# A normalised-graph network with an eigendecomposition inside: a shorter refinement of the eigenvectors, a shorter reflection step, and layer-norm scales on GpSimd in two portions

**Trace summary.** The page is one execution under the profiler, slowest core; times in us unless marked ns, Lnnn a source line. Parts: engine busy times, 40 slices in busy tenths (PEclk is TensorE's granted clock), DMA queues, the critical chain, the costliest instruction groups (busy, mean ns, idle before and its releaser), DMA issues.

```text
span 1510.0 us, 22169 instructions
## 1 busy us (share of the span) xinstructions
PE 1105.1 (73%) x5407; PEld 673.1 (45%) x5407; DVE 1023.0 (68%) x4055; ACT 743.4 (49%) x2047; POOL 306.4 (20%) x1038
## 2 busy tenths in 40 slices
PE   3777777777542340158788568999999999479997
PEld 2444555555421130145453356444454444346665
DVE  7777887777779999855676744444434353757876
ACT  2444444444342436024466457775545554367775
POOL 4045555555346551000000000000011030000000
PEclk9999999999999995569998689999999999589999
DMA  5000000000110000000000000000000000000001
GB/s 143 1 1 1 1 1 1 1 2 1 22 31 1 1 0 1 1 0 0 0 0 0 0 0 0 0 0 0 1 0 0 0 1 0 0 8 21 28 21 36
DMA packets 16657, 12.33 MB, mean 8 GB/s; under 512 B 665, under 2 KB 14530, under 8 KB 16578
## 3 DMA queue, kind: packets, MB, share of 16 engines
q1 hardware_dynamic: 16578, 11.49, 2.7%
HBM read 7.23 MB, written 4.19 MB: 8 GB/s over the span
## 4 chain that ended last, share of the span: by engine, by line
PE 53%; DVE 32%; issue 6%; ACT 6%; DMA 1%; DVEq 1%; ACTq 0%; POOL 0%; POOLq 0%
PE P L1370 31%; PE P L704 10%; DVE scal L337 2%; ACT arena L656 2%; DVE arena L467 2%; PE P L1512 2%; DVE arena L521 2%; DVE arena L523 2%; DVE bst_all L922 1%; DVE arena L472 1%; DVE bcol L366 1%; ACT hb L1177 1%; DVE arena L465 1%; PE P L1505 1%; DVE arena L343 1%
## 5 line engine op out<-in xcount | busy, mean ns | idle before, releaser
L1370 PE MATMUL P<-arena,WT 128*128 (+2 forms) x792 | 329.0, 579 | 3.9 <-ACT L1263 2.9
L1370 PEld LDWEIGHTS P<-arena,WT 128*128 128x128 f32 x792 | 151.9, 192 | 181.0 <-issue 167.1
L704 PE MATMUL P<-arena 1*128 1x127 f32 (+62 forms) x504 | 163.0, 431 | 80.8 <-ACT arena L656 57.4
L1276 ACT ACTIVATE arena<-P,bl 128x512 f32<-128x512 f32 (+1 forms) x252 | 153.5, 636 | 139.0 <-PE P L1370 131.6
L704 PEld LDWEIGHTS P<-arena 1*128 1x128 f32 x504 | 124.1, 306 | 132.7 <-DVE arena L347 109.3
L911 POOL COPY arena<-arena 128x512 f32<-128x512 f32 x16 | 21.2, 1366 | 647.0 <-DVE arena L1101 555.2
L1090 DVE TENSOR_TENSOR arena<-arena 128x512 f32<-128x512 f32 (+1 forms) x36 | 22.0, 610 | 137.5 <-ACT arena L1276 137.5
L648 ACT ACTIVATE arena<-arena 1x127 f32<-1x127 f32 (+62 forms) x126 | 32.2, 256 | 154.9 <-DVE arena L358 144.6
L1177 ACT ACTIVATE hb<-xN,nmr,rsd 128x128 f32 (+1 forms) x192 | 78.6, 482 | 55.8 <-PE P L1370 46.9
L197 POOL TENSOR_SCALAR lf<-lf 1x1 f32<-1x1 f32 x210 | 86.1, 410 | 21.9
L704 PE MATMUL P<-arena,Ib 128*128 128x46 bf16 (+1 forms) x318 | 35.5, 273 | 64.0 <-ACT arena L678 63.4
(11 more groups left out here) (497 smaller groups left out, 2514.3 us busy)
## 6 DMA issues: line engine op xcount, KB each, us to landing
out_dram<-xN SPq DMA_DIRECT2D x16, 256.0 KB, 2.3
Wn<-in_L_gnn_Wih_dram SPq DMA_DIRECT2D x4, 256.0 KB, 2.9
Wn<-in_L_gnn_Whh_dram SPq DMA_DIRECT2D x4, 256.0 KB, 2.9
Wqkv<-in_L_gnn_W_dram SPq DMA_DIRECT2D x1, 192.0 KB, 3.6
W1n<-in_L_gnn_W_dram SPq DMA_DIRECT2D x1, 128.0 KB, 4.1
W2n<-in_L_gnn_W_dram SPq DMA_DIRECT2D x1, 128.0 KB, 3.9
Wg<-in_L_gnn_Wg_dram SPq DMA_DIRECT2D x2, 64.0 KB, 3.6
adj<-in_adj_dram SPq DMA_DIRECT2D x1, 64.0 KB, 1.8
```

The costliest lines, as they stand in the source:

```text
L704: def mm(o,l,r,start=True,stop=True): return t.matmul(o,lhsT=l,rhs=r,start=start,stop=stop)
L1276: act(s.gt[u][gate][:,0:cols],P[4*u+gate][:,0:cols],f,bias=s.bl[:,4*(p-1)+gate:4*(p-1)+gate+1]).then_inc(ev('lstm_gates'),1)
L1370: def mm(o,l,r,start=True,stop=True,**k): return t.matmul(o,lhsT=l,rhs=r,start=start,stop=stop,**k)
```

**Old kernel.**

| What | us |
|---|---|
| time, median of 3 runs (range) | 1511.3 (1510.47 to 1511.42) |
| time of the profiled execution | 1511.8 |
| its span | 1510.0 |
| TensorE busy | 1105.1 (73%) |
| VectorE busy | 1023.0 (68%) |
| ScalarE busy | 743.4 (49%) |
| GpSimd busy | 306.4 (20%) |

**Task.**

```python
h = relu(layernorm(x)); _, U = eigh(L_norm)      # L_norm: symmetric, 128x128, from adj
x = x + U @ (relu(U.T @ h @ W1 + b1) @ W2 + b2)  # layer 0, spectral
h = relu(layernorm(x))                           # layer 1, two batch norms
x = x + bn(relu(bn((A_hat @ h) @ W1.T + b1)) @ W2.T + b2)
h = relu(layernorm(x))                           # layer 2, convolutions, then LSTMs over
...                                              # windows of 1 to 4 nodes
h = relu(layernorm(x))                           # layer 3, attention with 4 heads
x = x + attention(h, W, adj)
```

**Modification.** Reflection step: one floor instruction is gone, the root has a bias instead; ScalarE scales the vector as soon as the reciprocal is there, without its first two elements, which VectorE scales after `Bv`; the column is a transpose and the row `b` a product of the columns that are left. Eigenvectors: squares go to ScalarE; two products and the masks of the eigenvalue differences go to GpSimd; the chain of seven sign steps becomes a maximum over weighted bounds; the refinement uses the eigenvalues at hand, so the differences are inverted once for both rounds and no new diagonals are taken. Layer norm: GpSimd works out all scales alone, with a power, for 12 groups and then for 4; ScalarE waits for the first 12 before the next layer's first groups, for the last 4 after some rounds, and VectorE copies the next layer's first product before the last two groups' statistics. The residual products go to banks 6 and 7.

```diff
         def hh_step(k):
...
-            floor=c.mark(ts(scal[:,4:5],scal[:,7:8],-1.0,-1e-30,ALU.mult,ALU.min))
-            c.wait(floor)
+            c.wait(signed[k])
             v.wait_ge(ev('column_norm'),k+1)
-            h=c.mark(ts(scal[:,2:3],scal[:,9:10],scal[:,3:4],scal[:,4:5],ALU.mult,ALU.add))
+            h=c.mark(stt(scal[:,2:3],scal[:,3:4],scal[:,9:10],scal[:,9:10],ALU.subtract,ALU.mult))
...
+            ts(v_row[:,k:k+2],u[:,k:k+2],scal[:,10:11],None,ALU.mult).then_inc(ev('v_scaled'),1)
+            if k>=LEAF_FROM: leaf_at(2*(k-LEAF_FROM))
             v.wait_ge(ev('Bv'),k+1)
...
-            a.wait_ge(ev('v_unscaled'),k+1)
-            a.activation(v_row[:,k:N],u[:,k:N],ACT.Copy,scale=scal[:,10:11]).then_inc(ev('v_scaled'),1)
+            a.wait_ge(ev('v_scale'),k+1)
+            a.activation(v_row[:,k+2:N],u[:,k+2:N],ACT.Copy,scale=scal[:,10:11]).then_inc(ev('v_scaled'),1)
...
-            mm(P[4][:,0:1],reflector(k),I[0:1,0:1]).then_inc(ev('column_psum'),1)
+            t.transpose(P[4][:,0:1],reflector(k),I[0:1,0:1]).then_inc(ev('column_psum'),1)
             t.wait_ge(ev('next_column'),k+1)
-            t.transpose(P[0][0:1,0:N],bcol[:,:],I[:,:]).then_inc(ev('row_b_psum'),1)
+            mm(P[0][0:1,k:N],bcol[:,:],I[:,k:N]).then_inc(ev('row_b_psum'),1)
...
-        for b in (0,2,4,6,1,5,3):
-            c(ts(sign[:,1:2],bound_u[:,b:b+1],sign[:,0:1],None,ALU.subtract))
-            c(stt(sign[:,0:1],sign[:,1:2],bound_weight[:,b:b+1],sign[:,0:1],ALU.mult,ALU.add))
+        c(stt(bound_weight[:,0:7],bound_weight[:,0:7],col[:,0:1],gate[:,:],ALU.is_gt,ALU.mult))
+        c(v.tensor_reduce(col[:,1:2],bound_weight[:,:],AX.X,ALU.max))
+        c(ts(bound_weight[:,:],bound_weight[:,:],col[:,1:2],None,ALU.is_equal))
+        c(ttr(bound_weight[:,:],bound_weight[:,:],bound_u[:,:],sign[:,0:1]))
...
         for q in range(2):
...
-            c(v.reciprocal(Y_work[:,:],Y_work[:,:]))
-            c(tt(G[:,:],G[:,:],Y_work[:,:],ALU.mult))
-            c(tt(G[:,:],G[:,:],choice[:,:],ALU.mult))
-            c(tt(tmp[:,:],tmp[:,:],inv_down[:,:],ALU.mult))
-            c(stt(G[:,:],tmp[:,:],0.5,G[:,:],ALU.mult,ALU.add))
+            v.wait_ge(ev('A_times_X'),2*q+1)
+            tt(A_X[:,:],P[3][:,0:N],tmp[:,:],ALU.subtract).then_inc(ev('W_ready'),1)
+            if q==0:
+                v.wait_ge(ev('eigen_from_gpsimd'),2)
+                c(v.reciprocal(inverse_gap[:,:],gap[:,:]))
+                c.mark(tt(inverse_gap[:,:],inverse_gap[:,:],far[:,:],ALU.mult))
+            v.wait_ge(ev('A_times_X'),2*q+2)
+            c(tt(G[:,:],P[2][:,0:N],half_near[:,:],ALU.mult))
+            half=c.mark(stt(G[:,:],I[:,:],0.5,G[:,:],ALU.mult,ALU.add))
+            v.wait_ge(ev('X_times_W'),q+1)
+            c(tt(tmp[:,:],P[1][:,0:N],inverse_gap[:,:],ALU.mult))
+            tt(G[:,:],tmp[:,:],G[:,:],ALU.add).then_inc(ev('correction'),1)
+            if q==0: net.input_scale(v,c)
...
+        for first,last in ((0,FIRST_GROUPS),(FIRST_GROUPS,NG)): net.gpsimd_scales(eng,2,first,last)
...
+  def gpsimd_scales(s,eng,k,first,last):
+    eng.wait_ge(ev('layer_stats'),(k-2)*NB+l)
+    e.mark(tt(d,me,mo,ALU.subtract))
+    e.mark(tt(a,me,mo,ALU.add))
+    e(tt(cc,M2e,M2o,ALU.add))
+    e.mark(tt(d,d,d,ALU.mult))
+    e(ts(cc,cc,1.0/N,1e-5,ALU.mult,ALU.add))
+    e(ts(d,d,0.25,None,ALU.mult))
+    e(tt(cc,cc,d,ALU.add))
+    e(tt(b_,cc,s.neghalf[:,0:1].broadcast_to([N,l-f]),ALU.pow))
+    e(tt(d,b_,b_,ALU.mult))
+    e(tt(d,d,cc,ALU.mult))
+    e(ts(d,d,-0.5,1.5,ALU.mult,ALU.add))
+    e.mark(ts(a,a,-0.5,None,ALU.mult))
+    e(tt(rsd,b_,d,ALU.mult))
+    tt(nmr,a,rsd,ALU.mult).then_inc(ev('layer_scale'),1)
...
+        if not more: copy_z('expand_',0)
         v.wait_ge(ev('spectral_x'),2*it+3)
         s.ln_stats(v,xN,2*it)
...
-    s.act_ln_sqrt(a,2)
+    s.first_scales(a,2)
...
-    with a.Fori(0,NP-1) as it: hidden_b(it,True)
+    with a.Fori(0,4) as it: hidden_b(it,True)
+    s.last_scales(a,2)
+    with a.Fori(4,NP-1) as it: hidden_b(it,True)
```

More of the change, by code:

```diff
@@ L37 @@
 REFLECTOR_MASK=12
+LEAF_SIGN=112
 class Chain:
@@ L110, in build @@
     Y_work=sb("Y_work",[N,N])
-    bound_u=sb("bound_u",[N,7])
-    bound_weight=sb("bound_weight",[N,7])
+    bound_u=sb("bound_u",[N,8])
+    bound_weight=sb("bound_weight",[N,8])
+    bound_order=sb("bound_order",[N,7])
+    off_sign=sb("off_sign",[N,7])
     gate=sb("gate",[N,7])
@@ L268, in _ @@
         l(ts(leaf_g,leaf_f,1.0,-2.0,ALU.min,ALU.mult))
+        for place,b in enumerate((0,2,4,6,1,5,3)): eng.memset(bound_order[:,b:b+1],float(place+1))
+        eng.memset(bound_weight[:,7:8],0.5)
         ts(leaf[:,0:1],leaf_g,1.0,leaf[:,0:1],ALU.add,ALU.mult).then_inc(ev('leaf_from_gpsimd'),1)
+        e=Chain(eng,ev('gpsimd_step'))
+        e.n=c.n
+        eng.wait_ge(ev('twisted'),1)
+        e.mark(tt(inv_up[:,1:N],inv_up[:,1:N],off[:,1:N],ALU.mult))
+        tt(inv_down[:,0:N-1],inv_down[:,0:N-1],off[:,1:N],ALU.mult).then_inc(ev('eigen_from_gpsimd'),1)
+        eng.wait_ge(ev('gaps'),1)
+        e(tt(far[:,:],gap[:,:],gap[:,:],ALU.mult))
+        e(ts(far[:,:],far[:,:],4e-12,None,ALU.is_ge))
+        e.mark(ts(half_near[:,:],far[:,:],0.5,-0.5,ALU.mult,ALU.add))
+        e(ts(near[:,:],far[:,:],-1.0,1.0,ALU.mult,ALU.add))
+        tt(gap[:,:],gap[:,:],near[:,:],ALU.add).then_inc(ev('eigen_from_gpsimd'),1)
+        net.gpsimd_chain,net.neghalf=e,neghalf
+        for first,last in ((0,FIRST_GROUPS),(FIRST_GROUPS,NG)): net.gpsimd_scales(eng,2,first,last)
+        for first,last in ((0,FIRST_GROUPS),(FIRST_GROUPS,NG)): net.gpsimd_scales(eng,3,first,last)
         net.gpsimd_windows(eng)
+        for first,last in ((0,FIRST_GROUPS),(FIRST_GROUPS,NG)): net.gpsimd_scales(eng,4,first,last)
     @block.vector
@@ L327, in sign_of_x0 @@
             c.mark(ts(scal[:,0:1],x0,0.0,2.0,ALU.is_ge,ALU.mult))
-            c.mark(stt(scal[:,3:4],x0,-1.0,x0,ALU.mult,ALU.min))
-        sign_of_x0(0)
+            return c.mark(stt(scal[:,3:4],x0,-1.0,x0,ALU.mult,ALU.min))
+        signed=[sign_of_x0(0)]
         def hh_step(k):
@@ L360, in hh_step @@
                 v.wait_ge(ev('x_row'),k+2)
-                sign_of_x0(k+1)
+                signed.append(sign_of_x0(k+1))
             if k>=LEAF_FROM: leaf_at(2*(k-LEAF_FROM)+1)
@@ L524, in _ @@
         c.wait(b)
+        v.sem_inc(ev('twisted'),1)
         c(tt(G[:,:],G[:,:],D_down[:,:],ALU.subtract))
         c(tt(G[:,:],D_up[:,:],G[:,:],ALU.subtract))
-        c(tt(Y_work[:,:],D_down[:,:],D_down[:,:],ALU.mult))
-        c(tt(Y[:,:],D_up[:,:],D_up[:,:],ALU.mult))
+        c(tt(A_X[:,:],G[:,:],G[:,:],ALU.mult))
+        v.wait_ge(ev('squared'),2)
         c(tt(Y_work[:,:],Y_work[:,:],Y[:,:],ALU.add))
-        c(tt(Y[:,:],G[:,:],G[:,:],ALU.mult))
-        c(stt(Y_work[:,:],Y_work[:,:],(8*EPS)**2,Y[:,:],ALU.mult,ALU.add))
+        c(stt(Y_work[:,:],Y_work[:,:],(8*EPS)**2,A_X[:,:],ALU.mult,ALU.add))
         c(v.tensor_reduce(col[:,5:6],Y_work[:,:],AX.X,ALU.min))
         c(ts(choice[:,:],Y_work[:,:],col[:,5:6],None,ALU.is_le))
[L534 to L543, removed]
+        c.mark(ttr(Y_work[:,:],choice[:,:],G[:,:],col[:,6:7]))
+        v.wait_ge(ev('eigen_from_gpsimd'),1)
+        up=c.mark(stt(inv_up[:,1:N],choice[:,1:N],-1.0,inv_up[:,1:N],ALU.add,ALU.mult))
+        down=c.mark(stt(inv_down[:,0:N-1],choice[:,0:N-1],-1.0,inv_down[:,0:N-1],ALU.add,ALU.mult))
+        c.wait(up)
+        c.mark(v.tensor_tensor_scan(Y[:,:],inv_up[:,:],choice[:,:],0.0,ALU.mult,ALU.add))
+        c.wait(down)
         c(v.tensor_tensor_scan(Y_work[:,::-1],inv_down[:,::-1],choice[:,::-1],0.0,ALU.mult,ALU.add))
@@ L554, in _ @@
         v.wait_ge(ev('norm'),2)
[L555 to L561, removed]
-        v.wait_ge(ev('leaf_sign_everywhere'),1)
-        c(ts(sign[:,0:1],block_mass[:,0:1],P[4][:,0:1],None,ALU.mult))
@@ L564, in _ @@
-        c(tt(Y_work[:,:],Y[:,:],Y[:,:],ALU.mult))
+        norm=c.mark(v.reciprocal(pair_state[:,6:7],pair_state[:,1:2]))
+        ts(wide[:,0:N],I[:,:],pair_state[:,0:1],None,ALU.mult).then_inc(ev('eigenvalue_diagonal'),1)
+        c.wait(norm)
+        ts(Y[:,:],Y[:,:],pair_state[:,6:7],None,ALU.mult).then_inc(ev('Y_unit'),1)
+        eb,yb,ya=off[:,16::16],Y[:,16::16],Y[:,15:127:16]
+        c(ts(off_sign[:,:],eb,0.0,2.0,ALU.is_ge,ALU.mult))
+        v.wait_ge(ev('Y_unit'),1)
+        c(ts(block_mass[:,8:9],Y[:,0:1],0.0,2.0,ALU.is_ge,ALU.mult))
@@ new lines, in _ @@
+        c(stt(bound_u[:,0:7],off_sign[:,:],-1.0,yb,ALU.add,ALU.mult))
+        v.wait_ge(ev('leaf_sign_everywhere'),1)
+        c(ts(bound_u[:,7:8],block_mass[:,8:9],-1.0,P[4][:,0:1],ALU.add,ALU.mult))
+        c(tt(bound_u[:,0:7],bound_u[:,0:7],ya,ALU.add))
+        c(tt(bound_weight[:,0:7],bound_u[:,0:7],eb,ALU.mult))
+        c.mark(v.memset(gate[:,3:4],1.0))
+        c(stt(bound_weight[:,0:7],bound_weight[:,0:7],-1.0,bound_weight[:,0:7],ALU.mult,ALU.max))
+        c(ts(bound_u[:,0:7],bound_u[:,0:7],0.0,-2.0,ALU.is_ge,ALU.mult))
@@ L566, in _ @@
```

(151 more changed lines are left out.)

117 lines of the change are left out of this document (62 added, 55 removed).

**Outcome.** The kernel now needs 2.9% less time.

The changed kernel takes 1466.88 us (median of 4 runs, 1464.61 to 1467.56) against 1511.16 us before: ratio 0.9705, 95% interval 0.9688 to 0.9722, 44.3 us less. The forecast was 1462 us with a range of 1446 to 1481 us.

What follows compares the result with a forecast made beforehand. The prediction took three changed stretches, all on the chain that ended last, and added one term for each: 1511.3 - 11 (reflection steps) - 21 (eigenvectors) - 17 (layer norm) = 1462.3 us, with a range of 1446 to 1481 us.

Steps and rivals of the forecast that it cites:

- Reflection steps: Reflection loop: cheaper column and shorter VectorE scalar chain save 0.09 us in each of 126 steps, 11 us.
- Eigenvectors: End of recurrences to last update: some 7 us less up to the signed vectors, some 14 us after, together 21 us.
- Layer-norm scales: Before layers 1 to 3: GpSimd's fourteen instructions end during the last groups, saving 5.7 us at each of three places, 17 us.
- The other side: Scalings behind `Bv` cost 38 us, GpSimd's late power 18 us and its gain: 1546 us; chance of slower 0.03.

**Why the prediction was right, and the term that was wrong.**

The kernel became 44.3 us faster (1511.16 to 1466.88 us). The main cause is that the change shortened the long chains of small VectorE instructions ahead of the layers: 17.1 us in the 126 reflection steps and 21.2 us in the eigenvectors and their refinement, 38.3 us of the 44.3. With the old reflection steps put back alone the kernel took 1481.51 us, 15.8 us more; with the old refinement rounds put back alone it took 1476.89 us, 11.2 us more (12.9 us in their own stretch). The forecast of 1462 us was only 4.9 us off partly by luck: one term was 6 us too small and another 10 us too large, and they made up for each other.

**Reflection steps: forecast 11 us, measured 17.1 us. The mechanism was right, the size was not.** I had said that early steps, with wide rows, may lose, and that only late ones gain 0.25 us, and had taken 0.09 us as the mean. By the two traces, step by step, the mean gain is 0.04 us in the first 25, 0.06 us in the next 25, then 0.18, 0.20 and 0.21 us. So early steps lose nothing in the mean, and half-way the gain is nearly as large as at the end; the mean of all is 0.14 us. In a step about half-way, VectorE's row update started 0.96 us after the copy of the column, against 1.12 us, since the product that it waits for ended 0.11 us earlier and the scalar chain ahead of it 0.17 us earlier (both 0.85 us after the copy, against 0.96 and 1.02 us).

**Eigenvectors: forecast 21 us, measured 21.2 us.** I split it into 7 us up to the signed vectors and 14 us after them; the traces show 8.0 us (18.7 to 10.7) and 13.2 us (26.1 to 12.9). VectorE instructions of 0.3 us each wait for one another here, so what is taken out of the row comes off the time. For the refinement a run shows it (the 12.9 us above); that the 8.0 us ahead of it come off the time too is read from the traces, and no run put that part back alone.

**Layer-norm scales: forecast 17 us, measured about 7 us by stretch (8.7 - 3.8 + 2.2), 3.8 us when the old scales alone were put back (1468.27 against 1464.43 us on one chip).** I had taken 5.7 us at each of three places, on the ground that GpSimd's fourteen instructions end during the last groups. That is the step that failed. Thirteen of them take 0.23 to 0.34 us each, but the power takes 8.04 us for 48 columns, and the term gave it no price of its own. The first portion begins when the twelfth group's statistics are done (818.43 ahead of layer 2) and is ready 12.5 us later. ScalarE starts layer 2 at 830.97, 7.8 us after the last residual was added (823.20); the old way started it 5.2 us after the last residual (868.88 to 874.08). The 5.9 us that the term was taken from was too small as well: TensorE, counted from its last product, was idle 8.2, 9.1 and 10.7 us at the three places before, and 0.5, 10.5 and 10.8 us after. Place by place:

- Ahead of layer 1 the groups are slow (9.3 us per pair), GpSimd ends 1.3 us before the last spectral products do (695.99 against 697.27), and the gain is 9.0 us, more than the 5.7 us I gave it. The power still cost about 1.3 us here: without it the stretch is that much shorter.
- Ahead of layers 2 and 3 a pair of residuals takes 3.7 and 3.5 us, so from the start of the first portion only 4.8 and 4.6 us pass until the last residual is added, and the portion takes 12.5 us. ScalarE waits 11.5 and 11.6 us for GpSimd, and the new scales lose 3.1 and 1.4 us to the old ones.

With the power replaced by a product of the same shape, which leaves the inverse root out, the kernel took 1447.46 us against some 1465.7, and ScalarE's wait ahead of layer 2 fell from 11.5 to 3.7 us. With the power kept but portions of 8 and 8 groups in place of 12 and 4 it took 1442.99 us. So it is the power of a portion of 12 groups, begun too late, that took most of the third term, and not the move to GpSimd as such.

**The other side did not come.** I had named a power 6 us too long at three places, together with two scalings that hold up each step. The first came true at two places, where GpSimd ends 7.7 and 7.9 us behind the last residual, but the old scales had stood there too, so it cost only 3.1 and 1.4 us. The scalings cost nothing visible: the step in which they stand is 2.80 us against 2.99 us.

What stays open: layer 3's stretch is 3.7 us shorter than before (223.8 to 220.1) even with the scales of before. The table of the exponential, 1.28 us, now loaded after the first groups, is part of it. Another 1.9 us stand in the residual additions there, where a pair took 3.7 us before and takes 3.46 us with the changed kernel and with the old scales alike. That pace is not tied to the scales: ahead of layer 2 it was 3.46 us before, 3.67 us after and 3.46 us again with the old refinement rounds. What sets it was not found, and it moves a stretch by 1.5 to 2 us.

**What to carry to other kernels.**

Where a trace shows a row of small instructions that wait for one another, what is removed comes off the time, and the sum of the removed rows can forecast the gain: here 21 us against 21.2 in the eigenvectors. Where two chains meet, as in the reflection steps, the forecast was further off (11 against 17.1 us). Where work is moved beside other work, the forecast hangs on the longest instruction of the moved chain: look for the one operation that no row of the trace before shows, and size the first portion so that its chain ends before the work that hides it, here 8 groups instead of 12. The same chain hid almost wholly behind the slow groups ahead of layer 1 and stuck out behind the fast ones ahead of layers 2 and 3, so such a split is to be judged at each place by itself.

**What the runs showed of the hardware that was not expected.**

**GpSimd's power is some thirty times as long as its product, and linear in the columns.** Groups of the trace after and then of the run with portions of 8 (line, engine, operation, shapes, count, busy us, mean ns, idle before):

```profile
L955 POOL TENSOR_TENSOR nt<-nt,neghalf 128x48 f32<-128x48 f32 x3 | 24.1, 8040 | 0.2
L955 POOL TENSOR_TENSOR nt<-nt,neghalf 128x16 f32<-128x16 f32 x3 | 8.8, 2925 | 0.2
```

```profile
L955 POOL TENSOR_TENSOR nt<-nt,neghalf 128x32 f32<-128x32 f32 x6 | 32.7, 5452 | 0.5
```

16, 32 and 48 columns take 2.93, 5.45 and 8.04 us, 0.16 us for each column; a product of 48 columns on the same line took 0.27 us. The Trainium skill, page GPSIMD Engine Reference, section 4.1 Engine selection, puts GpSimd's two-input elementwise work at about twice VectorE's time. That row speaks of adding, multiplying and the maximum. The sums here are not far from it (0.33 us for 48 columns, against 0.27 us for 64 columns on VectorE before, so 1.6 times as long for a column); the power is not among them, and its 8.04 us is measured here alone.

**A VectorE sum took twice as long beside a GpSimd product.** The timeline at the end of the recurrences, after:

```profile
598.47 0.45 POOL L281 TENSOR_TENSOR arena<-arena,off 128x127 f32<-128x127 f32 x1 [40.05 <-DVEq L554]
598.49 0.58 DVE L555 TENSOR_TENSOR arena<-arena 128x128 f32<-128x128 f32 x1 [0.16 <-DVE arena L552]
...
598.88 0.46 POOL L282 TENSOR_TENSOR arena<-arena,off 128x127 f32<-128x127 f32 x1
599.11 0.38 DVE L556 TENSOR_TENSOR arena<-arena 128x128 f32<-128x128 f32 x1
599.52 0.29 DVE L557 TENSOR_TENSOR A_X<-arena 128x128 f32<-128x128 f32 x1
```

The same two differences took 0.29 us each before; beside the two products they take 0.58 and 0.38 us, 0.38 us more in all, and the next instruction, with GpSimd done, is back at 0.29. All seven traces with these two products show it (0.58 and 0.38 us). The Trainium skill, page SBUF — State Buffer, section "SBUF: two separate sides", says that a VectorE operation with two inputs from there and a GpSimd operation that reads there lock a shared port pair against each other, and that the later one waits for the whole of the earlier. The trace agrees that the products hold VectorE up, but not for their whole length: had the first difference waited for the product that began before it (598.47 + 0.45 = 598.92), it would by estimate have ended at 599.21 (0.29 us later), and it ended at 599.07.

**One wait differs from run to run.** In the bisection VectorE waits once for GpSimd's scalar work: 7.5 us before, 7.8 us after, 5.3 to 6.5 us in the six runs of the experiments, with the same instructions there. That alone moves the time by some 2 us between runs, and accounts for most of what the stretch of bisection and recurrences differs by (215.5 to 218.0 us). Whether it goes by the execution or by the chip is not shown: the two long waits are those of the first two traces, and the six others were taken at other times.
